# A vision-transformer block on eight cores: head matmuls reordered, row maxima subtracted as weights in the first and last step, last evictions on ScalarE and GpSimd

## The diff under test

In the head, the second half's patch matmuls of pixel chunks 1 and 2 are issued ahead of the third group's wait, the warm-up behind them has eight matmuls where it had four, and the second mean goes ahead of the first replication. In step 0 (from its second pair on) and in step 8, GpSimd's product is left out: the bf16 row maxima, broadcast over 36 columns, are the weights of 32 matmuls of 64 rows against a negative identity of 36 columns, in place of two matmuls of 288 columns; in both steps the next pair's maxima are issued ahead of the subtraction. The outputs of steps 6 and 7 are evicted by ScalarE into held, a tile that lies over the pixels, and gated and added by GpSimd; VectorE had gated them. The first half of step 8's output, which ScalarE and GpSimd took already, goes into held too. The three parts of the last output get a bank each.

```diff
...
         same_slot = sb("same_slot", [P, P], BF16)
+        own_row = sb("own_row", [P, T], BF16)
         mean_d = sb("mean_d", [P, P])
...
         VP = sb("VP", [P, 2, OWN, NH, HD, 2])
-        rowmax = sb("rowmax", [P, 2, 2, NH])
+        rowmax = sb("rowmax", [P, 2, 2, NH], BF16)
         maxdiag = sb("maxdiag", [P, 2, 2, NH, T], BF16)
...
         first_out = sq
+        held = xpix.rearrange("p (b c) n -> p b c n", c=KC)
...
         block = ctx.enter_context(nc.Block())
-        NTILES = 4
+        NTILES = 5
         LAST = STEPS - 1
+
+        straight = lambda s, p: s == LAST or (s == 0 and p > 0)
+        diagonals = lambda k: 2 * sum(not straight(j // PAIRS, j % PAIRS) for j in range(k))
         half = lambda u: slice(u * HALF, (u + 1) * HALF)
...
         OUT_BANKS = (0, 6)
+
+        LAST_BANKS = (0, 1, 3)
...
                 for m in range(KC):
-                    last = product(proj[k % 2][:, m * n:(m + 1) * n],
+                    last = product(bank[LAST_BANKS[k]][:, m * n:(m + 1) * n],
                                    [(wo[:, (LAST - 1) % WO, c, chunk(m)], OT[:, LAST % 2, c, LAST_PARTS[k]]) for c in range(KC)])
...
                     wait(("exp_done", k))
+                if straight(s, p):
+                    for c in range(2):
+                        wait(("max_ready", 2 * k + c + 1))
+                        for n in range(NH):
+                            for j in range(2):
+                                mm(scb[positions(j), c, n * T:(n + 1) * T], rowmax[slot(j), k % 2, c, n:n + 1].to_broadcast([SLOT, T]),
+                                   own_row[slot(j)], start=(n == 0), stop=False)
+                    return
                 for c in range(2):
-                    wait(("maxdiag_ready", 2 * k + c + 1))
+                    wait(("maxdiag_ready", diagonals(k) + c + 1))
                     mm(scb[:, c, 0:NH * T], same_slot[:], maxdiag[:, k % 2, c].rearrange("p h t -> p (h t)"), start=True, stop=False)
...
                     late_maxima = s < 2 and p + 1 == PAIRS // 2
-                    subtract_maxima(s, p)
+                    ends = s in (0, LAST)
+                    if not ends:
+                        subtract_maxima(s, p)
                     if p + 1 < PAIRS and not late_maxima:
...
                         maxima(s + 1, 0)
+                    if ends:
+                        subtract_maxima(s, p)
                     scores(s, p)
...
                 pe.wait_ge(tok_loaded[k], 32)
-                for u in range(UNITS if k == 0 else 1):
+                for u in range(UNITS if hi < FC else 1):
                     for m in range(KC):
...
                 if hi < FC:
-                    keep_warm(bank[3], 5 if k == 0 else 4)
-            lo, hi = TOK_GROUPS[1]
+                    keep_warm(bank[3], 5 if k == 0 else 8)
             add_patches(1, 0, lo, hi)
             mean(0, 0)
-            add_patches(1, 0, hi, FC)
             add_patches(1, 1, lo, hi)
             variance(0, 0)
-            add_patches(1, 1, hi, FC)
-
-            wait(("h_ready", KC + 1))
+            mean(0, 1)
             replicate(0, 0)
-            mean(0, 1)
             keep_warm(bank[7], 1)
...
             project_last_out(1, ("out_read", (LAST - 1) * UNITS))
-            project_last_out(2, ("half_kept", 1))
+            project_last_out(2)
...
                         f()
+
+            def hold_out(s, g):
+
+                act.wait_ge(S["out_done"], s * UNITS + g + 1)
+                act_f(held[:, s - LAST + 2, g], proj[g][:, 0:TOK], ACT.Identity, bias=obias[:, s - 1, g:g + 1], scale=1.0)\
+                    .then_inc(S["out_read"], 1)
...
             keep_patches(1, 0)
+            keep_patches(1, 1)
             root(0, 0)
-            keep_patches(1, 1)
             square(0, 1)
...
             })
-            for s in range(2, STEPS):
+            for s in range(2, LAST):
                 attend(s, work_of(s))
-
-            act.wait_ge(S["out_added"], LAST * UNITS)
+            hold_out(LAST - 2, 0)
+            hold_out(LAST - 2, 1)
+            attend(LAST, {1: [lambda: hold_out(LAST - 1, 0)], 2: [lambda: hold_out(LAST - 1, 1)]})
+
             act.wait_ge(S["out_done"], LAST * UNITS + 1)
             for m in range(KC):
-                last = act_f(gated[:, m, half(0)], proj[0][:, m * HALF:(m + 1) * HALF], ACT.Identity,
+                last = act_f(held[:, 2, m, half(0)], proj[0][:, m * HALF:(m + 1) * HALF], ACT.Identity,
                              bias=obias[:, LAST - 1, m:m + 1], scale=1.0)
...
             dve.wait_ge(S["table_loaded"], 16)
+            v.tensor_copy(own_row[:], const("negdiag")).then_inc(S["tiles_ready"], 1)
             v.tensor_copy(same_slot[:], const("same_slot")).then_inc(S["tiles_ready"], 1)
...
                 if k >= 2:
-                    dve.wait_ge(S["maxdiag_ready"], 2 * (k - 1))
+                    dve.wait_ge(*((S["score_done"], k - 1) if straight((k - 2) // PAIRS, (k - 2) % PAIRS) else
+                                  (S["maxdiag_ready"], diagonals(k - 1))))
                 dve.wait_ge(S["max_mm"], k + 1)
...
                     dve.wait_ge(gate_loaded[LAST - 1], 16)
-                    dve.wait_ge(S["out_added"], LAST * UNITS)
+                    dve.wait_ge(S["out_added"], (LAST - 2) * UNITS)
                 part, n = LAST_PARTS[k], LAST_PARTS[k].stop - LAST_PARTS[k].start
                 for m in range(KC):
-                    last = v.scalar_tensor_tensor(out=gated[:, m, part], in0=proj[k % 2][:, m * n:(m + 1) * n],
+                    last = v.scalar_tensor_tensor(out=gated[:, m, part], in0=bank[LAST_BANKS[k]][:, m * n:(m + 1) * n],
                                                   scalar=obias[:, LAST - 1, m:m + 1], in1=gate_all[:, LAST - 1, part], op0=ALU.add, op1=ALU.mult)
...
                 dve.wait_ge(S["out_read"], (LAST - 1) * UNITS + k)
+                if k == 1:
+                    dve.wait_ge(S["out_added"], LAST * UNITS)
                 v.tensor_tensor(h[:, :, part], gated[:, :, part], h[:, :, part], ALU.add).then_inc(S["out_added"], 1)
...
                         gate_out(s - 2, 1)
-                    if p == 0 and s == LAST:
-                        gate_out(s - 2, 0)
-                        gate_out(s - 2, 1)
                     for f in work.get(p, ()):
...
                     work[0] += [router_probs, router_top]
-                if s == LAST:
-                    work[2].append(lambda: gate_out(s - 1, 0))
                 work[0].append(lambda: normalize(s - 1, PAIRS - 1))
...
                     work[p].append(lambda p=p: normalize(s, p - 1))
-                if s == LAST:
-                    work[3].append(lambda: gate_out(s - 1, 1))
                 if s == 2:
...
+            def add_held(s):
+                b = held[:, s - LAST + 2]
+                pool.wait_ge(gate_loaded[s - 1], 16)
+                for g in range(KC):
+                    pool.wait_ge(S["out_read"], (s - 1) * UNITS + g + 1)
+                    g_.tensor_tensor(b[:, g], b[:, g], gate_all[:, s - 1], ALU.mult).then_inc(S["held_gated"], 1)
+                    pool.wait_ge(S["held_gated"], (s - LAST + 2) * UNITS + g + 1)
+                    pool.wait_ge(S["out_added"], (s - 1) * UNITS + g + 1)
+                    g_.tensor_tensor(h[:, g], b[:, g], h[:, g], ALU.add).then_inc(S["out_added"], 1)
+
             def split_out_w(s):
...
             add_rope(1, 1)
-            for p in range(1, PAIRS):
-                spread_max(0, p)
             for t in range(3):
...
                 for p in range(PAIRS):
-                    if p + 1 < PAIRS:
+                    if s < LAST and p + 1 < PAIRS:
                         spread_max(s, p + 1)
-                    elif s < LAST:
+                    elif s + 1 < LAST:
                         spread_max(s + 1, 0)
...
                         add_out(1)
-                    if s > 3 and p == (3 if s == 4 else 1):
+                    if 3 < s < LAST and p == (3 if s == 4 else 1):
                         add_out(s - 2)
+                    if s == LAST and p == 0:
+                        add_held(s - 2)
                     if p == 1 and 1 < s < LAST:
...
                         split_w(s + 2, 1)
-            add_out(LAST - 1)
-
-            first = gated[:, :, half(0)]
+            add_held(LAST - 1)
+
+            first = held[:, 2, :, half(0)]
             pool.wait_ge(gate_loaded[LAST - 1], 16)
```

More of the change, by code:

```diff
@@ L187, in build @@
             "r_done r_ready rmean_done rcentered rsquared rvar_done rvar_kept root_step rdiag_ready rrep_done r_normed r_relu "
-            "logit_done gstep gexp top_ready gates_step gates_ready gtr_copied gate_stored first_gated last_sums half_kept half_gated half_added out_stored").split()}
+            "logit_done gstep gexp top_ready gates_step gates_ready gtr_copied gate_stored first_gated last_sums held_gated half_kept half_gated half_added out_stored").split()}
         TOK_GROUPS = ((0, 1), (1, 3), (3, FC))
```

## The computation

```python
# x: 64 images of 3 x 96 x 96, float32; T = 36 tokens an image, D = 256, 16 heads of 16
h = einsum("bnf,df->bnd", patches(x), W) + b                      # patches of 16 x 16
h = h + attention(layernorm(h), w_qkv, w_out) + b_out             # with rotary embedding
# mixture of 8 attention experts, on xn = layernorm(h)
r = relu(layernorm(xn @ rW1.T + rb1) * ln_g + ln_b)
gates = top2_normalized(softmax(r @ rW2.T + rb2))                 # 2 of 8 experts a token
out = 0
for e in range(8):                                                # every expert is computed
    q, k, v = (xn @ w[e].T + b[e] for w, b in (q, k, v))
    p = softmax(q @ k.T * 16 ** -0.5)                             # per image and head, 36 x 36
    out += ((p @ v) @ oW[e].T + ob[e]) * gates[e][..., None]
return h + out
```

## Where the time went without the edit

| what | value |
| --- | --- |
| three runs | 197.35, 194.44, 197.05 us; median 197.05 |
| profiled execution, its own time | 197.1 us |
| its span on the slowest core (core 5) | 195.0 us; the cores lie between 190.1 and 195.0 |
| TensorE matmuls busy | 170.6 us, 87% of the span |
| VectorE busy | 137.4 us, 70% |
| ScalarE busy | 114.5 us, 59% |
| GpSimd busy | 112.8 us, 58%; of it maxdiag products 47.7 us, 72 of 683 ns |
| chain that ended last | PE 55%, DVE 13%, POOL 9%, DMA 8%, issue 7%, ACT 4% |

### One profiled run, no edit

How to read it: one execution, slowest core, us unless ns; L and a number is a source line. 1 busy time by engine, 2 the same in 40 slices (tenths; PEclk the granted TensorE clock), 3 DMA queues, 4 the chain that set the end, 5 groups by cost and what they waited for, 6 DMA issues and landing times.

```text
span 195.0 us, 8989 instructions; the slowest of 8 cores (190.1 to 195.0 us)
## 1 busy us (share of the span) xinstructions
PE 170.6 (87%) x3952; PEld 138.1 (71%) x3952; DVE 137.4 (70%) x306; ACT 114.5 (59%) x245; POOL 112.8 (58%) x137
## 2 busy tenths in 40 slices
PE   7879996888789788899898879989998999998980
PEld 6779874667668666678676658867877878885670
DVE  0003777558346679688999869996997896999782
ACT  3012754745596678896676466846956966662120
POOL 8200355730222127685585758999987985963921
PEclk9979999999999999999999999999999999999997
DMA  7859930000000160121200182314341003010002
GB/s 154 238 164 277 314 138 3 5 5 0 3 0 3 40 125 7 54 67 49 57 3 7 32 246 63 87 34 129 78 151 35 3 7 87 5 32 5 3 3 61
DMA packets 7061, 13.54 MB, mean 69 GB/s; under 512 B 1256, under 2 KB 2800, under 8 KB 7024
## 3 DMA queue, kind: packets, MB, share of 16 engines
q1 hardware_dynamic: 6592, 12.09, 22.1%
q10 hardware_dynamic: 432, 0.88, 1.8%
HBM read 12.67 MB, written 0.30 MB: 67 GB/s over the span
## 4 chain that ended last, share of the span: by engine, by line
PE 55%; DVE 13%; POOL 9%; DMA 8%; issue 7%; ACT 4%; ACTq 1%; DVEq 0%; POOLq 0%
PE proj L324 23%; PE scb L468 6%; POOL maxdiag L1256 5%; DMA xpix<-in_pixels 5%; PE valb L500 4%; PE scb L456 4%; PE mxb L445 3%; DVE rowmax L963 3%; PE valb L488 3%; PE proj L396 3%; DMA gate_all<-gate_dram 3%; DVE rsum L976 2%; PE valb L324 2%; POOL h L1233 2%; ACT VP L765 2%
## 5 line engine op out<-in xcount | busy, mean ns | idle before, releaser
L1256 POOL TENSOR_TENSOR maxdiag<-rowmax,ct 128x288 bf16<-128x288 f32 x72 | 47.7, 683 | 53.3 <-DVE rowmax L963 52.9
L963 DVE TENSOR_REDUCE rowmax<-mxb 128x8 f32<-128x288 f32 x72 | 29.5, 452 | 14.4 <-PE mxb L445 14.0
L976 DVE RECIPROCAL rsum<-valb 128x144 f32<-128x144 f32 x35 | 36.7, 1050 | 3.4 <-PE valb L488 3.1
L774 ACT ACTIVATE probs<-scb 128x576 f32<-128x576 f32 x36 | 23.5, 652 | 26.2 <-PE scb L468 26.1
L324 PE MATMUL proj<-x_hi,w_hi 128*128 128x288 f32 x84 | 27.5, 328 | 3.0 <-DVE gated L1012 0.9
L1247 POOL TENSOR_TENSOR w_lo<-wx,w_hi 128x512 fp32r<-128x512 f32 x21 | 26.5, 1278 | 0.0
L954 DVE TENSOR_SCALAR KM<-kf,ct 128x288 bf16<-128x288 f32 x36 | 23.6, 695 | 4.1 <-ACT kf L712 3.2
L324 PE MATMUL proj<-x_lo,w_hi 128*128 128x288 f32 x84 | 24.8, 295 | 0.0
L468 PE MATMUL scb<-QM,kf 32*36 32x72 f32 x1152 | 24.6, 222 | 0.1
L324 PE MATMUL proj<-x_hi,w_lo 128*128 128x288 f32 x84 | 24.6, 293 | 0.0
L324 PEld LDWEIGHTS proj<-x_hi,w_hi 128*128 128x128 f32 x84 | 15.7, 187 | 9.1 <-issue 4.0
(11 more groups left out here) (164 smaller groups left out, 315.1 us busy)
## 6 DMA issues: line engine op xcount, KB each, us to landing
wx<-in_wqkv SPq DMA_DIRECT2D x15, 256.0 KB, 3.1
wx<-in_wqkv SPq DMA_DIRECT2D x3, 768.0 KB, 10.7
wo<-in_wout SPq DMA_DIRECT2D x8, 256.0 KB, 4.3
gate_all<-gate_dram SPq DMA_DIRECT2D x8, 144.0 KB, 3.5
w<-in_w_attn SPq DMA_DIRECT2D x2, 512.0 KB, 5.5
xpix<-in_pixels ACTq DMA_DIRECT2D x1, 432.0 KB, 9.5
tokw<-in_tok_W SPq DMA_DIRECT2D x1, 384.0 KB, 7.5
ct<-in_table SPq DMA_DIRECT2D x1, 375.0 KB, 9.4
```

The source lines that it names most:

```text
L774: act_f(probs[:, k % 2].rearrange("p c h t -> p c (h t)"), scb[:, :, 0:NH * T], ACT.Exp, scale=HD ** -0.5)\
L963: v.tensor_reduce(rowmax[:, k % 2, c], mxb[:, c, 0:NH * T].rearrange("p (h t) -> p h t", t=T), AX, ALU.max)\
L976: v.reciprocal(rsum[:, k % 2], (bank[2] if at_end else valb[k % 2])[:, HT:2 * HT]).then_inc(S["rsum_ready"], 1)
L1256: g_.tensor_tensor(maxdiag[:, k % 2, c], rowmax[:, k % 2, c].unsqueeze(2).to_broadcast([P, NH, T]), const("negdiag").unsqueeze(1).to_broad ...
```

## A guess before measuring

Limits differed where the change acts; TensorE bound the middle steps, which carry the shift. Head 1.0, step 0 1.1, step 8 -0.4 and end 1.7 sum to 3.4 us, about 193.6; forecast 193.4 us, range 191.2 to 195.6.

## Timing with the edit

The kernel now needs 2.7% more time.

The changed kernel took 202.0 us (median of 4 runs, 200.46 to 204.87) against 196.56 us for the kernel before in the same comparison: ratio 1.0272, 95% interval 1.0208 to 1.0336. It is slower by 2.7%, where 193.4 us had been forecast. Times are medians over all runs, while ratios and their intervals leave out runs in a slower state, in which cores of one or both dies run at a lower clock, so the two can differ a little. The slowest core of the profiled execution spans 199.5 us (core 4); the cores lie between 193.5 and 199.5. The median of the cores' spans went from 192.3 to 196.7.

What follows compares the result with a forecast made beforehand.

Steps and rivals of the forecast that it cites:

- The cost of the small matmuls: Step 8: 32 small matmuls at 16 ns each, 0.5 us a pair against 0.26, 1.0 us more over four pairs.
- The stall before the second pair: Step 8: this stall goes, about 0.6 us of idle time saved.
- step 8 loses 0.4 us: Step 8: 0.6 us of idle time saved against 1.0 us more for small matmuls, a net loss of 0.4 us.
- The way to slower: Seven pairs: small matmuls wait for own weights, 54 ns each, 8.5 us more, near 202 us; slower by over 2%: 0.05.
- The head: Kernel start: filling TensorE's wait for the last pixels and shortening the norm chain give 1.0 us.
- filling the gap: Head: work moved into TensorE's 2.04 us gap before the last pixels' matmuls saves about 0.9 us in their run.
- The start that was to be 0.4 us late: Head: the last pixels' matmul run starts perhaps 0.4 us late, behind the longer warm-up.
- the shorter norm chain: Head: eight second-half records no longer stand between mean and variance, worth another 0.5 us.
- Step 0: Step 0: value copies start about 0.8 us earlier and the last wait for GpSimd drops out, 1.1 us in all.
- The end: Kernel end: first half's sum ready earlier, last part near 190.7 us, its store starting about 1.7 us earlier.

## Looking back

### Why the prediction was wrong

The main cause of the 5.4 us that the kernel became slower (202.0 against 196.56 us) is that TensorE ran out of instructions in the last step. Its instructions come in transfers of 16 KB, which hold some 252 matmuls and weight loads. The change put 32 small matmuls with 32 weight loads in place of two of each, 60 records more for each of seven pairs of images. A pair of step 8 without its projection has 240 such records and takes 2.1 us when nothing stops it. In step 8 TensorE then stopped for 2.03 us and for 1.01 us on the slowest core, behind records 7,729 and 7,982 of its matmuls and weight loads, the same on all cores and 253 apart, and the step's TensorE part grew from 14.3 to 19.1 us (medians of the cores). With the wide matmuls put back and the rest of the change kept the stops were gone, the part took 14.8 us and the kernel was 0.65% slower than before instead of 2.7%. With 108 records added in the head the stop stayed at the same count (7,730) and so moved to other code, which rules out a dependency at the place. With 30 small matmuls a pair, for which nothing waits, added to the kernel before, stops of 0.2 to 1.1 us came up in its step 8, and the one run took 200.45 us against 196.11; of the 2.7 us that its step 8 grew by, some 2.0 are the added matmuls' own time.

Point by point:

- The cost of the small matmuls. The forecast took 16 ns each, 0.5 us a pair. That held: the next matmuls start 0.50 us behind. The stall before the second pair went too, as forecast (first to second pair 2.07 instead of 2.63 us in the run with 108 records more in the head, where no stop falls into it). What failed was the step from there to the time, "step 8 loses 0.4 us": it priced TensorE's work and left the supply of its instructions, and what a stop does to the clock, at nothing. The step lost 4.8 us, of which the stops are 3.0 us on the slowest core and 4.0 us on the two cores whose clock held.
- The way to slower. The forecast named one, small matmuls that wait for their own weights at 54 ns each and a kernel near 202 us. The time was met by luck and the mechanism not: the weight loads stayed hidden (16 ns a matmul, no run shows the 54), and the loss stood in a few long stops. Slower by over 2% had been given a chance of 0.05.
- The clock behind the stop. After the 2.03 us stop the slowest core's TensorE ran near its lower level for 3.4 us, and the four projections took 1.96 us instead of 1.24. The clock fell so on six of the eight cores. This was not in the sum.
- The head, forecast at 1.0 us. It gave none (first maxima at 25.2 us, before at 25.1), and with the old head and the wide matmuls the kernel took 195.32 us against 197.64 with the new one, by the ratios 0.9% or about 1.9 us less. Three terms were off. The 0.9 us for filling the gap came from one core whose granted clock was 0.50 there, so that twelve matmuls took 2.55 us; the seven others ran them in 1.74 us before as well, and all in 1.64 after. The start that was to be 0.4 us late, behind the longer warm-up, was 1.15 us late: the third group's matmuls started at 11.64 us, the pixels had landed at 10.49 (medians of the cores; before, 11.11 and 11.07). And the shorter norm chain gave 0.3 us, not 0.5 (mean to first rotary matmul 4.3 instead of 4.6 us). On two cores, one of them the slowest, the clock now fell at 19 us, behind the norm chain's idle stretches, and the first maxima came over 3 us later than on the rest. Over all profiled runs that was so on 5 of 40 cores with the new head and on none of 24 with the old.
- Step 0, forecast at 1.1 us. From the first maxima to the fourth pair's scores it gained 0.6 us (10.9 to 10.3), and the next stretch gave back 0.3. The order alone gives 0.5 of the 0.6 where the clock holds: with the wide matmuls back in the new order the median was 10.3 us too. Where the clock fell near 30 us the stretch took 11.4 to 11.8 us: on three cores of that kernel, and on four of the one with the small matmuls in step 8 alone. What the small matmuls save in waiting for GpSimd stands against a stop of 0.4 to 1.3 us behind record 947, on all cores of the changed kernel.
- The end, forecast at 1.7 us. It held: from the fourth pair's scores to the last matmul 5.6 instead of 6.1 us, and from there to the end of the span 3.35 instead of 4.50, 1.7 us together. The first half's sum no longer ends last.

So the kernel gained about 2 us at the end and in step 0 and lost more than twice that in step 8. With the wide matmuls back, step 8 also met waits of 1.2 us for GpSimd, which then gates and adds held outputs ahead of the product; they take back part of what the end gains, and so the two percentage points are the small matmuls against wide ones with that wait, not against the wide ones alone.

What stays open: a stop is as long as the time from the transfer's start to TensorE's next matmul less what the old piece's last records still take (2.79 less 0.76 us on the slowest core); with 108 records more in the head 114 to 190 records were left instead of some 80, and the stop was 0.6 to 1.5 us. The trace shows when a piece's transfer starts, but not what asks for it, nor why it starts later in one alignment. And why the old head's advantage is 1.9 us, when the first maxima differ by 0.7 us, was settled only in part, by the slower clock on single cores.

### What to carry to other kernels

Count instructions as well as engine time: where one wide matmul becomes many small ones, work out how many records a stretch holds and how long it takes. Here 253 records of the last step, with the full clock, went in 2.30 us on one core, and TensorE then stood for 2.03 us; the sign is "issue" idle time in the midst of a run of like matmuls, at a fixed count from the start. Fill a gap only up to what ends it on the earliest core, and read what a gap costs from all cores, not from the slowest alone.

### What the runs showed of the hardware

- In the 64 core traces of the eight profiled kernels no two transfers of TensorE's instructions started less than 3.2 us apart; each took about 1.0 us (median; 53 of 2,040 over 1.5), and where TensorE had stopped for over 0.4 us in scores, values or maxima, it started again 2.2 to 3.4 us behind the start of the last transfer (median 2.4, 164 stops).
- The same TensorE code took 19.1, 16.3 or 16.0 us in step 8 (medians of the cores), with 0, 108 more or 180 fewer records ahead of it. That is up to 3.1 us, 1.6% of this kernel, by the place of the code in the stream.
- 32 matmuls of 64 rows and 36 bf16 columns, each with its own broadcast weights, went through in 0.50 us, 16 ns each.
